# Regrouped ones matmuls, a reload of x three steps on, and a norm turn in the sums' bank

**Profiler page.** How to read it: one execution, slowest core, us unless ns; L and a number is a source line. 1 busy time by engine, 2 the same in 40 slices (tenths; PEclk the granted TensorE clock), 3 DMA queues, 4 the chain that set the end, 5 groups by cost and what they waited for, 6 DMA issues and landing times.

```text
span 439.6 us, 7452 instructions; the slowest of 8 cores (435.7 to 439.6 us)
## 1 busy us (share of the span) xinstructions
PE 418.4 (95%) x2098; PEld 295.2 (67%) x2098; DVE 247.8 (56%) x404; ACT 189.8 (43%) x325; POOL 140.4 (32%) x121
## 2 busy tenths in 40 slices
PE   5988999999999989999979999999999999999997
PEld 5766865654565646656734468888888888888885
DVE  3468646568465736556683595445444875554423
ACT  1262336666465534543377954212154533333310
POOL 4036058544334345642854420400512111110000
PEclk9899999999999989999999999999999999999999
DMA  6967875405133450513322436311213453331002
GB/s 177 300 196 168 202 178 137 82 6 121 24 74 74 106 135 14 127 30 75 73 73 64 154 105 201 101 49 54 91 48 98 143 192 97 95 98 48 0 1 95
DMA packets 23351, 45.15 MB, mean 103 GB/s; under 512 B 3472, under 2 KB 3600, under 8 KB 23312
## 3 DMA queue, kind: packets, MB, share of 16 engines
q1 hardware_dynamic: 23312, 44.68, 36.9%
HBM read 29.92 MB, written 2.10 MB: 73 GB/s over the span
## 4 chain that ended last, share of the span: by engine, by line
PE 84%; DVE 4%; DMA 4%; issue 4%; ACT 2%; POOL 2%; SPq 0%; ACTq 0%; DVEq 0%; POOLq 0%
PE ps L537 19%; PE st_pair L665 10%; PE s_pair L665 10%; PE ps L467 8%; PE s_pair L588 7%; PE ps L503 7%; PE st_pair L571 6%; PE ps L420 5%; PE ps L477 5%; PE ps L518 3%; DMA stack<-rows 2%; DMA xz<-x_part 1%; DVE neg_max L1009 1%; POOL y_sums L1173 1%; PE ps L442 1%
## 5 line engine op out<-in xcount | busy, mean ns | idle before, releaser
L1009 DVE TENSOR_REDUCE neg_max<-s_pair 128x1 f32<-128x512 f32 x120 | 77.2, 685 | 60.4 <-PE s_pair L588 59.8
L822 ACT ACTIVATE probs<-st_pair 128x512 f32<-128x512 f32 x116 | 62.8, 594 | 52.9 <-PE st_pair L571 52.3
L1173 POOL TENSOR_TENSOR x_sums<-probs 128x512 f32<-128x512 f32 x32 | 41.5, 1316 | 96.6 <-ACT probs L822 88.6
L872 ACT ACTIVATE hid_full<-ps,vec 128x512 f32<-128x512 f32 x32 | 21.9, 684 | 67.3 <-PE ps L537 62.9
L665 PE MATMUL st_pair<-w_ring,hid 128*128 128x512 f32 x192 | 48.9, 390 | 0.0
L1092 DVE CAST hid<-hid_full 128x512 fp32r<-128x512 f32 x32 | 13.9, 434 | 61.9 <-PE s_pair L665 60.7
L665 PE MATMUL s_pair<-w_ring,hid 128*128 128x512 f32 x192 | 48.8, 389 | 0.0
L537 PE MATMUL ps<-xnT,w_ring 128*128 128x512 f32 x192 | 47.9, 395 | 0.0
L537 PE MATMUL ps<-attnT,w_ring 128*128 128x512 f32 x192 | 46.1, 389 | 0.0
L1173 POOL TENSOR_TENSOR y_sums<-probs 128x512 f32<-128x512 f32 x32 | 41.6, 1321 | 10.4 <-ACT probs L822 7.4
L588 PE MATMUL s_pair<-stack 96*128 96x512 f32 x120 | 43.0, 437 | 1.0 <-DVE neg_max L1009 0.7
(11 more groups left out here) (155 smaller groups left out, 569.9 us busy)
## 6 DMA issues: line engine op xcount, KB each, us to landing
stack<-staging SPq DMA_DIRECT2D x84, 128.0 KB, 2.3
raw_high<-w SPq DMA_DIRECT2D x32, 256.0 KB, 2.7
raw<-w SPq DMA_DIRECT2D x31, 256.0 KB, 2.7
wt_raw_attn<-wt_attn SPq DMA_DIRECT2D x4, 512.0 KB, 11.1
xz<-x_part SPq DMA_DIRECT2D x2, 1024.0 KB, 11.6
wt_raw_ffn<-wt_ffn SPq DMA_DIRECT2D x4, 512.0 KB, 7.3
stack<-staging_second SPq DMA_DIRECT2D x12, 128.0 KB, 5.0
xz<-x_part SPq DMA_DIRECT2D x2, 512.0 KB, 7.2
```

Of the source, the lines that this page charges most:

```text
L822: act.activation(probs[:, 2 * (m % PRING) + e, :], ST[e][:], ACT.Exp, scale=SCALE).then_inc(full_done, 1)
L1009: dve.tensor_reduce(neg_max[:, h // 2 % 2, h % 2, s + e:s + e + 1], s_banks(bb, (SUB * h + s) // 2)[1][:, e, :], AX.X, ALU.max, negate=Tru ...
L1173: pool.tensor_tensor(y_sums[:, e, :] if y else x_sums[:, part, e, :], probs[:, 2 * (first % PRING) + e, :], probs[:, 2 * (second % PRING) ...
```

**Old kernel.**

| what | value |
|---|---|
| time, median of 3 (lowest to highest) | 440.08 us (439.67 to 440.5) |
| time of the profiled execution | 441.12 us |
| its span on the slowest core (core 1) | 439.6 us |
| spans of the other cores | 435.7 to 437.3 us |
| mean granted TensorE clock, core 1 / others | 0.992 / 0.995 to 1.000 of full speed |
| busy: TensorE, VectorE, ScalarE, GpSimd | 95%, 56%, 43%, 32% of the span |
| chain that ended last, by engine | TensorE 84%, VectorE 4%, DMA 4%, issue 4%, ScalarE 2%, GpSimd 2% |

**Task.**

```python
xn = _modulate(_layernorm(x, ln1_w, ln1_b), shift_a, scale_a)      # shift, scale from t_emb @ wt_attn
q, k, v = xn @ wq + bq, xn @ wk + bk, xn @ wv + bv                 # 16 heads of 32
attn = softmax(q @ k.T / sqrt(32))
x = residual + (attn @ v) @ wo + bo
xn = _modulate(_layernorm(x, ln2_w, ln2_b), shift_f, scale_f)
x = residual + gelu(xn @ w1 + b1) @ w2 + b2
```

**Patch.** In the steps that have ones matmuls, the natural scores go ahead of values and ones matmuls, and the ones matmuls move from even to odd m, right behind the values matmuls; the call for the first half of the last group stays where it was, behind the passes. The reciprocals' first steps go one step earlier. In the first pass every turn of maxima goes behind the natural scores. The third norm turn (f = 2) goes to the bank `SUM`, and the ones matmuls of group 6 wait for its copy. The reload of x is issued at step 5 of the last pass instead of 2, and the additions of its bias go to later steps. One weight split goes from step 48 to 50.

```diff
-        SUMS_AT = {16 * g + 16 + 8 * part: (g, part) for g in range(2 * NG) for part in range(2)}
+        SUMS_AT = {16 * g + 14 + 8 * part: (g, part) for g in range(2 * NG) for part in range(2) if (g, part) != (2 * NG - 1, 0)}
...
-        RECIP_AT = {16 * g + 25 + c: (g, c) for g in range(2 * NG) for c in range(3)}
+        RECIP_AT = {16 * g + 24 + c: (g, c) for g in range(2 * NG) for c in range(3)}
...
-        FW_SPLIT_AT = {37: 0, 48: 2, 54: 1, 58: 3, 60: 4}
+        FW_SPLIT_AT = {37: 0, 50: 2, 54: 1, 58: 3, 60: 4}
...
-        RESID_AT = {7: 0, 13: 1, 17: 2, 21: 3}
+        RESID_AT = {12: 0, 14: 1, 18: 2, 22: 3}
...
         def f_bank(f):
-            return TR if f else G
+            return (G, TR, SUM, TR)[f]
...
                     if part == 0:
                         wait(pe, sums_turned, g)
+                        if g == 2 * NG - 2:
+                            wait(pe, ft_copied, 3)
...
+                def natural_scores(b, tau, live):
+
+                    t, s = tau // SUB, tau % SUB
+                    rel, h = (t + 4) // NH, (t + 4) % NH
+                    if rel in live and tau % 2 == 0:
+                        pair = (SUB * h + s) // 2
+                        if s == 0:
+                            wait(pe, stack_landed[h % RING], 3 * DMA * (2 * (b + rel) + h // RING + 1))
+                        for e in range(2):
+                            wait(pe, max_done, 64 * (b + rel) + 2 * pair + e - (3 if b == -1 else 1))
+                            pe.matmul(s_banks(b + rel, pair)[0][e][:], r(stack[0:96, 0, h % RING, (s + e) * P:(s + e + 1) * P]),
+                                      r(stack[0:96, 1, h % RING, :]), start=True, stop=True).then_inc(s_ready, 1)
...
+                            if 64 * b + tau in SUMS_AT:
+                                natural_scores(b, tau, live)
                             if m % 2 == 1 and m >= 3:
                                 attend((m - 3) // 2)
                             if 2 * m in SUMS_AT:
                                 add_keys(*SUMS_AT[2 * m])
                         for when, kind, rel, n in TURNS:
-                            if kind == "neg" and when == tau and when % 2 == 0 and rel in live:
+                            if kind == "neg" and b >= 0 and when == tau and when % 2 == 0 and rel in live:
                                 turn_maxima(b + rel, n, 64 * b + when)
...
+                        if 64 * b + tau not in SUMS_AT:
+                            natural_scores(b, tau, live)
...
                             if kind == "neg":
-                                if when % 2:
+                                if when % 2 or b < 0:
                                     turn_maxima(b + rel, n, 64 * b + when)
...
+                                elif bank is SUM:
+                                    wait(pe, sums_turned, 2 * NG - 2)
...
-                        if b == NB - 1 and tau == 2:
+                        if b == NB - 1 and tau == 5:
                             wait(sp, x_turned, KD * NB)
                             sp.dma_start(xz[:], x_v[0]).then_inc(resid_landed, DMA)
```

**Forecast.** TensorE was taken to bound the kernel from the first scores to the two-layer part; 2.0 + 2.2 + 0.8 + 0.3 = 5.3 us off 440.1 gave 434.8 us, range 431.3 to 438.3.

**Effect.** Slower: a run takes 1.8% more time than it did.

| | before | after |
|---|---|---|
| time, median (lowest to highest) | 440.03 us (439.67 to 440.5) | 448.4 us (447.21 to 449.77) |
| ratio to before, 95% interval | | 1.0185 (1.0164 to 1.0207) |
| spans of the eight cores in the profiled run | 435.7 to 439.6 us | 441.5 to 446.7 us |

A forecast was written before the change was run, and what follows sets the result against it.

The forecast's parts named there:

- the ones matmuls regrouped behind the values matmuls: At 14 regrouped calls: each gives back 0.20 us, 2.8 us in all, counted as 2.0 us off.
- the later reload of x: Issued three steps later, behind the stack loads, it ends TensorE's 2.17 us idle for the maxima rows: 2.2 us off.
- the clock: Behind that stall, eight ones matmuls hold the chain 1.70 us instead of 0.99: about 0.8 us off, perhaps not every core.
- the new bank of the third norm turn: The turn loses its 2.10 us wait, most of it moving to the ones matmuls awaiting its copy: 0.3 us off.
- worst case: Later reload catches the next maxima rows, 2.17 us stall returns, GpSimd's adds late, copy wait full 2 us: 441.3 us.
- the rule that TensorE bounds the kernel: First scores to two-layer part: shortening TensorE's order shortens the time, except where the chain runs over transfer, ScalarE or GpSimd.
- The adds of GpSimd: Needed two steps sooner by the moved ones matmuls; by the spacing of the steps they are ready; no time counted.

**Why the prediction was wrong.**

The prediction was 434.8 us, in 431.3 to 438.3 us; measured were 448.4 us. It took four terms off the time: 2.0 us for the ones matmuls regrouped behind the values matmuls, 2.2 us for the later reload of x, 0.8 us for the clock, and 0.3 us for the new bank of the third norm turn. Its worst case, 441.3 us, was made of other waits than those that came. Below, m counts the steps with turned scores (from which ScalarE makes exponentials): m = 7 is the first with regrouped ones matmuls, m = 49 lies shortly ahead of the norm turns, m = 63 is the last.

**The main cause: the ones matmuls were the cover of ScalarE's exponentials.** They stood in even steps, between the turned scores and the turn of the maxima, where TensorE would otherwise wait for ScalarE. Moved into the odd steps, which have the values matmuls already, they made 11 odd steps 9.6 us longer and the 11 even steps that they left only 6.0 us shorter (and the other steps 2.2 us longer), as TensorE now waits there. Between the first regrouped step and m = 49, TensorE's idle time on one core rose from 1.79 to 8.46 us, and the cores took 136.4 us there instead of 130.6 in the median. The regrouping alone, on the kernel before, took 449.88 us; everything but the regrouping took 438.27 us. With the exponentials of the emptied steps cut to a quarter of their columns, the changed kernel fell to 442.88 us, and the stretch by 4.8 us, while the same cut was worth 0.5 us, not clear of noise, in the kernel before: that tells a lost cover from a change of matmul shape or from a clock. From m = 49 to 63, where TensorE's idle time rose from 3.3 to 5.8 us at full clock, nearly all for ScalarE, the regrouping alone lost time as well (41.4 us at full clock in place of 39.2); no run shortened ScalarE's work there, so that part of the cause is read from the waits alone.

**The step that failed** is the rule that TensorE bounds the kernel and that what shortens its order of work shortens the time, applied to a call moved from one step to another. The term that it gave, 2.0 us off, measured about 10 us on: the regrouping alone has a ratio of 1.0227 to the kernel before. The prediction left out places where the chain before ran over ScalarE, but not those where the move itself would make it do so. It counted what the call costs where it stands, and not what runs behind it on the other engines. The rows to read were the ones of ScalarE beside the ones matmuls: two exponentials of 1.08 us in all and then the copy that the next projection needs. Before, in the step m = 28, that copy was through at 139.50 us, and the natural scores ahead of the projection at 139.75 us. A full TensorE was the sign of a good cover, not of spare time elsewhere.

**The saving of the regrouping itself was there, and by the chain's rows larger than forecast.** The prediction gave 0.20 us per call for the shorter score pair behind it. In the chain a call cost 0.99 us and 0.20 us behind it; directly behind values matmuls it costs 0.86 us, and the price of going back is paid once for both: 0.33 us per call, 4.6 us for 14 as an estimate from these rows. The Trainium skill says on its page "TensorEngine Tiling (Array Packing)", section "Key Properties", that a change of tiling mode drains TensorE; the 0.20 us behind a 128x32 group agree with that. TensorE's busy time shows less of it: it falls by 0.87 us from m = 7 to 49, with 11 of the 14 calls, and by 2.0 us where both kernels had the short exponentials (128.7 to 126.7 us on cores at full clock). One reason is that a score pair whose second matmul waits counts as busy (0.95 us in place of 0.63 in the timeline); where the rest went stays open. The idle time rose by 6.67 us.

**Why ScalarE's copy came so late** is its fixed order: in the step m = 28 the turned maxima were ready about 139.47 us (a turn of 0.28 us from 139.19), and their copy started at 140.49 us, behind two exponentials from 139.38 us. The Trainium skill's page "TensorE: Matmul & The Clock Gate", section "Architectural detail: the array is 16× 32×32, not 1× 128×128", calls ScalarE's queue strictly first in, first out; the trace agrees. With the copy put ahead of the exponentials, the way from m = 7 to 49 fell by 2.7 us on every core; the kernel's time fell to 446.38 us, with an interval that overlaps that of the change as it was.

**The adds of GpSimd**, the sums of exponentials that the ones matmuls need, were forecast to be ready two steps sooner, and were: from m = 7 to 63 no wait of TensorE for them is listed, before or after.

**The later reload of x** did what was said: the scores that waited 2.17 us for a row of maxima behind it no longer wait. But this wait was on one core of eight. That core, the slowest of its run, took 134.6 us from m = 7 to 49, at a mean granted clock of 0.987, the others 130.6 at full clock. In the three kernels profiled here with the reload at its old step, 3 of 24 cores waited for such a row (0.7 to 2.2 us); in the five with the later one, none of 40. The prediction took 2.2 us, and 0.8 us for the clock, off the time of the slowest core, but the next core was 2.3 us below it in that run (437.3 against 439.6 us). With everything but the regrouping the gain was 1.8 us, where these terms and the bank's came to 3.3 us. How much of the 1.8 us is the reload's was not measured apart. In the changed kernel the clock went the other way: at full clock the way from m = 49 to 63 takes 41.6 us, and 42.6 to 44.7 us on the four cores with a lower granted clock there, the slowest core (43.1 us) among them; before, three cores had a lower one, and the slowest was not one of them.

**The third norm turn** was forecast to lose its 2.10 us wait and most of it to come back at the ones matmuls, a gain of 0.3 us. In the changed kernel the turn no longer waits and the ones matmuls wait 1.10 us for its copy, about half. The gain was larger in the old order of calls and absent in the new one. With all but the regrouping, the ones matmuls behind the turn did not wait, and the way from m = 49 to 63 took 38.1 us in place of 39.2 before. With the regrouping it took 41.4 us at full clock with the turn in its old bank and 41.6 us with the rest of the change: no gain. The medians of these two, 44.7 and 42.1 us, differ by the clock, as seven of eight cores had a lower one in the first and four in the second. A turn of maxima waits 1.2 us for the copy of the next norm turn in both, so that this wait comes with the regrouping.

**Left out of the sum** was the first pass, where the turns of maxima go behind the natural scores. The first turned scores start about 1.5 us earlier in kernels that have this (47.5 to 48.1 us, against 48.8 to 49.5 us without it), but the steps up to m = 7 give up to 1.7 us of that back in their medians. That part was not run alone, and why it is given back stays open.

**What to carry to other kernels.**

Before moving work on the engine that bounds, read what the other engines do while it runs where it stands: work that stands between a producer and the consumer of another engine's result is a cover, and moving it is free only if the step it leaves has something else to pass the time. Compare the step that becomes shorter with the longest chain of the other engines through that step (here exponentials and copy), not with TensorE's own sum. And a wait seen on the slowest core alone is worth at most about the distance to the next core.

**What the runs showed of the hardware.**

Eight 128x32 ones matmuls took 0.99 us between score pairs and 0.86 us directly behind eight values matmuls of the same shape, beside the 0.20 us that the pair behind such a group takes longer.

The same wait need not cost the same clock. In the kernel before, all eight cores waited 2.1 us at the third norm turn; from 220 to 240 us three of them (0, 3 and 7) show a granted clock of 0.91 of full speed, the other five 1.00. Core 0 and core 1 of the kernel before (stretch, length, busy us and instructions of each engine, granted clock, DMA share, GB/s):

```profile
core 0: us, PE busy (x) PEld busy (x) DVE busy (x) ACT busy (x) POOL busy (x), PEclk, DMA share, GB/s
220.00:240.00 20.00, 17.26 (x88) 9.07 (x84) 10.32 (x16) 13.28 (x23) 8.87 (x7) 0.91 0.25 80
```
```profile
220.00:240.00 20.00, 16.73 (x94) 8.59 (x93) 12.95 (x19) 15.59 (x28) 9.53 (x8) 1.00 0.18 46
```

Eight cores with the same order of work therefore spread by 1.6 us between m = 49 and 63 before (39.1 to 39.2 us on the five, 40.6 to 40.7 us on the three). With all but the regrouping, where that wait is gone, all eight show the full clock there and take 38.1 to 38.2 us.
